# Second pair of token tiles: down projections as 2x2x2 steps of seven products, with stored weight operands

**Profiler page.** How to read it: one execution, slowest core, us unless ns; L and a number is a source line. 1 busy time by engine, 2 the same in 40 slices (tenths; PEclk the granted TensorE clock), 3 DMA queues, 4 the chain that set the end, 5 groups by cost and what they waited for, 6 DMA issues and landing times.

```text
span 706.8 us, 10153 instructions
## 1 busy us (share of the span) xinstructions
PE 693.5 (98%) x3698; PEld 575.8 (81%) x3698; DVE 448.2 (63%) x685; ACT 312.9 (44%) x554; POOL 398.9 (56%) x399
## 2 busy tenths in 40 slices
PE   8989999999999999999999999999999999999997
PEld 7868788888888888877888888888888888888786
DVE  6795365646756574678655365856576566758864
ACT  4577834425254334435487642334243423523330
POOL 4678586575563765445548776554663646423341
PEclk9999999999999999999999999999999999999999
DMA  7115320511101021202046341107103410433683
GB/s 245 38 60 201 130 90 31 179 47 73 60 31 59 31 67 41 72 1 104 31 150 238 125 175 52 42 28 268 60 31 82 187 60 31 156 112 132 234 294 116
DMA packets 21905, 73.55 MB, mean 104 GB/s; under 512 B 2784, under 2 KB 2784, under 8 KB 18912
## 3 DMA queue, kind: packets, MB, share of 16 engines
q1 hardware_dynamic: 21856, 72.89, 29.3%
HBM read 55.06 MB, written 17.83 MB: 103 GB/s over the span
## 4 chain that ended last, share of the span: by engine, by line
PE 91%; DVE 5%; POOL 2%; ACT 1%; issue 1%; POOLq 0%; DVEq 0%; ACTq 0%
PE bank L1260 28%; PE bank L1261 28%; PE bank L1262 28%; PE bank L1424 2%; PE bank L1279 1%; POOL wop_lo L481 1%; DVE xt_lo L950 1%; PE bank L1375 1%; PE bank L1433 1%; PE bank L1386 1%; PE bank L1267 1%; DVE xb_lo L1170 1%; ACT f L666 1%; DVE g L1180 0%; DVE f L1147 0%
## 5 line engine op out<-in xcount | busy, mean ns | idle before, releaser
L469 POOL TENSOR_TENSOR wop_lo<-raw,wop_hi 128x512 fp32r<-128x512 f32 x80 | 84.2, 1053 | 143.6 <-ACT wop_hi L577 141.2
L1260 PE MATMUL bank<-xt_hi,wop_hi 128*128 128x512 f32 x352 | 137.4, 390 | 2.4 <-DVE xt_lo L950 1.7
L1262 PE MATMUL bank<-xt_hi,wop_lo 128*128 128x512 f32 x352 | 137.0, 389 | 0.0
L1261 PE MATMUL bank<-xt_lo,wop_hi 128*128 128x512 f32 x352 | 136.9, 389 | 0.0
L1147 DVE TENSOR_TENSOR f<-f,bank 128x512 f32<-128x512 f32 x112 | 77.0, 688 | 72.1 <-PE bank L1262 72.1
L1260 PE MATMUL bank<-xb_hi,wop_hi 128*128 128x512 f32 x272 | 107.5, 395 | 2.9 <-DVE hb L1029 1.4
L1261 PE MATMUL bank<-xb_lo,wop_hi 128*128 128x512 f32 x272 | 105.9, 389 | 0.0
L1262 PE MATMUL bank<-xb_hi,wop_lo 128*128 128x512 f32 x272 | 105.9, 389 | 0.0
L469 POOL TENSOR_TENSOR wop_lo<-wsum,wop_hi 128x512 fp32r<-128x512 f32 x80 | 102.8, 1307 | 0.0
L1262 PE MATMUL bank<-h_hi,wd_lo 128*128 128x512 f32 x256 | 99.6, 389 | 0.0
L1260 PE MATMUL bank<-h_hi,wd_hi 128*128 128x512 f32 x256 | 99.6, 389 | 0.0
(11 more groups left out here) (122 smaller groups left out, 1154.8 us busy)
## 6 DMA issues: line engine op xcount, KB each, us to landing
raw<-in_w_in SPq DMA_DIRECT2D x40, 512.0 KB, 3.8
raw_down<-in_w_down SPq DMA_DIRECT2D x16, 512.0 KB, 3.4
q_dram<-rb SPq DMA_DIRECT2D x4, 1024.0 KB, 4.9
ra<-q_dram SPq DMA_DIRECT2D x4, 1024.0 KB, 7.2
ra<-u_dram SPq DMA_DIRECT2D x4, 1024.0 KB, 4.9
y_dram<-ra SPq DMA_DIRECT2D x3, 1024.0 KB, 10.0
f<-in_x SPq DMA_DIRECT2D x8, 256.0 KB, 7.2
raw<-in_w_v SPq DMA_DIRECT2D x4, 512.0 KB, 4.9
```

The source lines that it names most:

```text
L469: pool.tensor_tensor(wop(wop_lo, gamma, op, ops), src, f32(wop(wop_hi, gamma, op, ops)), ALU.subtract)\
L1260: pe.matmul(out, w[0], a[0], start=first, stop=False, skip_group_check=onto)
L1261: pe.matmul(out, w[0], a[1], start=False, stop=False, skip_group_check=onto)
L1262: return pe.matmul(out, w[1], a[0], start=False, stop=last, skip_group_check=onto)
```

**Old kernel.**

| | before |
|---|---|
| median of 3 runs | 708.09 us (707.95 to 708.3) |
| profiled execution | 708.63 us |
| its span in the profile | 706.8 us |
| TensorE busy | 693.5 us (98%), 3698 matmuls |
| VectorE busy | 448.2 us (63%) |
| GpSimd busy | 398.9 us (56%) |
| ScalarE busy | 312.9 us (44%) |
| bytes moved by DMA | 73.55 MB, 104 GB/s |
| chain that ended last | PE 91%, DVE 5%, POOL 2%, ACT 1% |

**Computes.**

```python
xn = _layernorm(x, axis=-1)
# linear attention branch
q = elu(heads(xn @ Wqk + bqk)); k = q
v = silu(xn @ Wv + bv); u = silu(xn @ Wu + bu)
kv = einsum('bhnd,bhne->bhde', k, v)
out = einsum('bhnd,bhde->bhne', q, kv)
s = (u * (layernorm(out) * ln_g + ln_b)) @ Wo + bo
# gated feed-forward branch
gated = silu(xn @ w_gate.T) * (xn @ w_up.T)
g = silu(gated @ w_down.T)
return x + s * g
```

**Patch.** In the first pair each group's weight operands (hi and lo of the seven blocks, 1792 KB) are stored to DRAM once made, and the second pair reads them back in place of the raw weights; GpSimd and ScalarE make no group weights in the second pair. Of its eight down projections the first seven become a 2x2x2 step of seven products for each of two groups of 128 output columns. Their weight operands come from the first pair as well: per step it stores the three plain blocks and four sums of w_down. The second pair forms four sums of h (T1 to T4) on GpSimd, splits them, and adds product by product to f; f then holds intermediate sums, which four subtractions (`f_finish`) resolve before the last, plain down projection. The second half of such a projection, with the attention products and transposes, moves behind the third product of the up group. `sums`, `h_parts` and `drained` are only semaphore counts, `p1` is merged into `u2`.

```diff
+        ops_dram = scratch("ops_dram", (NG, 2, P, SLOT))
+        wd_dram = scratch("wd_dram", (2, P, 2 * TILE))
+        seven_dram = scratch("seven_dram", (NCP - 1, P, 2, N_PROD, OP))
...
+        PART_OPS = ((A11, 2, 0), (S1, 2, 2), (S3, 2, 4), (A22, 1, 6))
...
+            def store_ops(gamma):
+                for n in range(4):
+                    sp.wait_ge(w_split, splits(ring(gamma), n + 1))
+                    for lo, tensor in enumerate((wop_hi, wop_lo)):
+                        sp.dma_start(part_in_dram(gamma, lo, n), f32(part_of(tensor, gamma, n)))\
+                          .then_inc(ops_stored[gamma % 2], 16)
+            def load_ops(gamma, which=(1, 0, 3, 2)):
                 if gamma > LAST:
                     return
+                j = gamma % NG
+                for n in which:
+                    if j == K0 + 1 or j == K0 and n == 3:
+                        sp.wait_ge(v_ready, 2 * NB * 2)
+                    else:
+                        sp.wait_ge(prod_done, prods(gamma - (1 if j == K0 else 2), (5, 4, 7, 6)[n]))
+                    if j <= K0 + 1:
+                        sp.wait_ge(ops_stored[(NG - 1 - j) % 2], 16 * 8 * (NG // 2))
+                    for lo, tensor in enumerate((wop_hi, wop_lo)):
+                        sp.dma_start(f32(part_of(tensor, gamma, n)), part_in_dram(j, lo, n))\
+                          .then_inc(ops_loaded[j % 2][n], 16)
...
+            def store_wd(c):
+                sp.wait_ge(d_split, 2 * (c + 1))
+                for lo in range(2):
+                    if c == NCP - 1:
+                        sp.dma_start(wd_dram[lo], f32(wd[:, 2 * lo * TILE:2 * (lo + 1) * TILE])).then_inc(wd_stored, 16)
+                        continue
+                    sp.dma_start(seven_dram[c][:, lo, A11, :], f32(wd_plain(lo, 0)[:, 0:OP])).then_inc(wd_stored, 16)
+                    sp.dma_start(seven_dram[c][:, lo, A12:A22 + 1, :].rearrange("p a n -> p (a n)"),
+                                 f32(wd_plain(lo, 1))).then_inc(wd_stored, 16)
+            def store_ds(c):
+                sp.wait_ge(ds_split, 2 * (c + 1))
+                for lo, tensors in enumerate((xb_hi, xb_lo)):
+                    sp.dma_start(seven_dram[c][:, lo, S1:S4 + 1, :].rearrange("p a n -> p (a n)"), f32(ds_stage(tensors)))\
+                      .then_inc(ds_stored, 16)
+            def load_sevens(c, g_, first, last):
+                columns = slice(g_ * P, (g_ + 1) * P)
+                if first == A11 and last == S4:
+                    sp.dma_start(f32(wd[:, 0:2 * N_PROD * P]).rearrange("p (a n) -> p a n", n=P),
+                                 seven_dram[c].rearrange("p l a n -> p (l a) n")[:, :, columns]).then_inc(wd_loaded, 16)
+                    return
+                for lo in range(2):
+                    sp.dma_start(f32(wd_sevens()[:, lo, first:last + 1, :]), seven_dram[c][:, lo, first:last + 1, columns])\
+                      .then_inc(wd_loaded, 16)
+            def load_wd(c):
+                sp.wait_ge(f_ready, sums(NCP + c, 0))
+                if c == NCP - 1:
+                    for lo in range(2):
+                        sp.dma_start(f32(wd[:, 2 * lo * TILE:2 * (lo + 1) * TILE]), wd_dram[lo]).then_inc(wd_loaded, 16)
+                    return
+                if c == 0:
+                    sp.wait_ge(wd_stored, 64 * (NCP - 1) + 32)
+                    sp.wait_ge(ds_stored, 32 * (NCP - 1))
+                load_sevens(c, 0, A11, S4)
+            def load_wd_second(c):
+                sp.wait_ge(f_ready, sums(NCP + c, 4))
+                load_sevens(c, 1, A11, A11)
+                load_sevens(c, 1, S1, S3)
+                sp.wait_ge(f_ready, sums(NCP + c, N_PROD))
+                load_sevens(c, 1, A12, A22)
+                load_sevens(c, 1, S4, S4)
...
+            def next_weights(gamma):
+                if gamma < NG:
+                    load_raw(gamma)
+                    store_ops(gamma - 2)
+                else:
+                    load_ops(gamma)
...
                     if c < NCP - 1:
-                        load_raw(gate(p, c + 1))
-                        load_raw(up(p, c + 1))
+                        next_weights(gate(p, c + 1))
+                    if p == 0 and c < NCP - 1:
+                        next_weights(up(p, c + 1))
+                        store_wd(c)
+                        store_ds(c)
+                        load_down(c + 1)
                     elif p == 0:
+                        store_ops(gate(0, c))
+                        store_ops(up(0, c))
                         load_wv_again()
-                        load_raw(group(1, K0))
+                        load_ops(group(1, K0), (1, 0))
                         sp.wait_ge(c22_done, up(0, c) + 1)
                         load_bv()
-                        load_raw(group(1, K0 + 1))
-                    load_down(NCP * p + c + 1)
+                        load_ops(group(1, K0), (3, 2))
+                        load_ops(group(1, K0 + 1))
+                        store_wd(c)
+                        load_wd(0)
+                    elif c >= 1:
+                        load_wd_second(c - 1)
+                        load_wd(c)
...
+            def down_sums(c):
+                a11, a21 = raw_down[:, 0, 0:OP], raw_down[:, 0, OP:2 * OP]
+                a12, a22 = raw_down[:, 1, 0:OP], raw_down[:, 1, OP:2 * OP]
+                pool.wait_ge(d_loaded, 16 * (c + 1))
+                pool.wait_ge(w_split, splits(ring(gate(0, c + 1)), 3))
+                pool.tensor_tensor(wsum[:, 0, :], a21, a22, ALU.add).then_inc(ds_sum, 1)
+                pool.tensor_tensor(wsum[:, 2, :], a11, a21, ALU.subtract).then_inc(ds_sum, 1)
+                pool.wait_ge(ds_sum, 4 * c + 1)
+                pool.tensor_tensor(wsum[:, 1, :], wsum[:, 0, :], a11, ALU.subtract).then_inc(ds_sum, 1)
+                pool.wait_ge(ds_sum, 4 * c + 3)
+                pool.tensor_tensor(wsum[:, 3, :], wsum[:, 1, :], a12, ALU.subtract).then_inc(ds_sum, 1)
+            def down_sum_los(c):
+                for n in range(2):
+                    pool.wait_ge(ds_hi, 2 * c + n + 1)
+                    half_ = slice(n * TILE, (n + 1) * TILE)
+                    pool.tensor_tensor(ds_stage(xb_lo)[:, half_], wsum[:, 2 * n:2 * n + 2, :].rearrange("p a n -> p (a n)"),
+                                       f32(ds_stage(xb_hi)[:, half_]), ALU.subtract).then_inc(ds_split, 1)
+            def h_sums(C):
+                c = C - NCP
+                b11, b12, b21, b22 = (hb[:, i, :] for i in (BLOCK_11, BLOCK_12, BLOCK_21, BLOCK_22))
+                pool.wait_ge(h_done, 3 * C + 3)
+                pool.wait_ge(h_split, h_parts(C, 2))
+                pool.tensor_tensor(h_sum(T1), b12, b11, ALU.subtract).then_inc(ht_sum, 1)
+                pool.wait_ge(ht_sum, 4 * c + 1)
+                pool.tensor_tensor(h_sum(T3), b22, b12, ALU.subtract).then_inc(ht_sum, 1)
+                pool.wait_ge(ht_sum, 4 * c + 2)
+                pool.tensor_tensor(h_sum(T2), b22, h_sum(T1), ALU.subtract).then_inc(ht_sum, 1)
+                pool.wait_ge(h_split, h_parts(C, 3))
+                pool.wait_ge(ht_sum, 4 * c + 3)
+                pool.tensor_tensor(h_sum(T4), h_sum(T2), b21, ALU.subtract).then_inc(ht_sum, 1)
+            def h_sum_los(C):
+                for n, op in enumerate(H_SUMS):
+                    pool.wait_ge(ht_hi, 4 * (C - NCP) + n + 1)
+                    pool.tensor_tensor(h_operand(1, op), h_sum(op), f32(h_operand(0, op)), ALU.subtract).then_inc(ht_split, 1)
...
+            for c in range(NCP):
+                if c % 2 == 1:
+                    power(NT + c // 2)
+                if c < NCP - 1:
+                    h_sums(NCP + c)
+                    h_sum_los(NCP + c)
...
+                    if gamma in (K0, K0 + 1):
+                        act.wait_ge(v_ready, 2 * NB)
                     else:
                         act.wait_ge(prod_done, prods(gamma - 2, n))
+                        act.wait_ge(ops_stored[gamma % 2], 16 * 8 * (gamma // 2))
...
+            def f_add_seven(C, g_):
+                c11, c12_, c21_, c22_ = (f[:, n, :] for n in (g_, NK + g_, 2 + g_, NK + 2 + g_))
+                for n, (b, dst, first) in enumerate(((0, c22_, True), (2, c22_, False), (3, c22_, False), (1, c22_, False),
+                                                     (0, c11, True), (2, c12_, True), (3, c21_, True))):
+                    dve.wait_ge(f_ready, sums(C, 7 * g_ + n + 1))
+                    if C == NCP and first:
+                        dve.tensor_copy(dst, bank[4 + b][:, :]).then_inc(f_added, 1)
+                    else:
+                        dve.wait_ge(f_added, sums(C, 7 * g_ + n) if not first else sums(C, 0))
+                        dve.tensor_tensor(dst, dst, bank[4 + b][:, :], ALU.add).then_inc(f_added, 1)
+            def f_finish():
+                dve.wait_ge(f_added, sums(2 * NCP - 1, 0))
+                for g_ in range(2):
```

(183 more changed lines are left out.)

113 lines of the change are left out of this document (69 added, 44 removed).

**Estimate beforehand.** TensorE, busy for all of 30.00 us in a step, was taken to bound the kernel. 708.1 - 9.4 saved + 4.0 for stalls and late weights = 702.7 us, range 698.5 to 710; faster 0.72.

**Effect.** The edit cost 2.8% of the run time.

The changed kernel takes 728.76 us (median of 4 runs, 725.56 to 730.52) against 708.19 us: ratio 1.0283, interval 1.025 to 1.0316. The profiled execution took 730.52 us and spans 728.7 us, 21.9 us more than before.

A forecast was written before the change was run, and what follows sets the result against it.

The forecast's parts named there:

- The saving: Down projections of the second pair: 42 matmuls in place of 48, seven steps, 9.4 us saved on TensorE's path.
- the term for the pauses: Seven-product steps of the second pair: an estimated 0.5 us of TensorE stall per step, 3.5 us in all.
- the 0.5 us for everything else: Outside the seven steps: 0.5 us allowed for late weights.
- Token sums: Second pair, after an up group: h's last block 1.4 us late, then GpSimd; 9.2 us against 10.1 us of matmuls.
- Second half of the down operands: Second pair: 384 KB, needed 4.0 us after release, must land in time; 256 KB took 2.0 us, 512 KB 3.4 us.
- The strongest way to the other side: Operand reads queue behind 1.8 MB of gate weights, 2 us late in each of seven steps: 713 us; slower 0.20.
- GpSimd should hold that: First pair: GpSimd's four weight sums and two low halves, about 5.6 us per step, fit beside 17.2 of 30 us busy.

**Why the prediction was wrong.**

The prediction took 9.4 us for 42 matmuls fewer on TensorE's path, gave back 4.0 us for new pauses and came to 702.7 us, faster. The kernel took 728.76 us. The saving is real; the term for the pauses, 0.5 us a step, was mis-sized by far: 2.8 us a step were lost. So was the 0.5 us for everything else, where the first pair, the attention sums and the end lost 11.8 us.

**Main cause.** In the seven-product steps of the second pair TensorE waits for operands that other engines and SyncE's in-order queue hand over too late: the token sums of h, about 1 us late in each of seven steps, and the second half of the down operands, some 3 us late in two of them and followed once by half clock. With SyncE's wait for a store of y to land moved later in its queue, and the token sums left out, the kernel took 713.59 us (1.0070 of the kernel before, where the full change has 1.0283). That removes 15.2 of the 20.6 us that the change lost; in the profiled executions 14.3 us of it lie in the six steps from the second to the seventh. (Leaving the sums out is a probe and not a mend: the result needs them.)

**The saving, borne out in the main.** Six matmuls of 0.227 us fewer per step are 1.36 us. With those two causes gone, the six steps from the second to the seventh were 5.9 us shorter than before the change, out of 6 x 1.36 = 8.2 us. Most of the missing 2.3 us are short late starts, 0.03 to 0.33 us and 0.11 us for the matmul after it, at the second half of the down operands in each step.

**Half a microsecond of pause per step, wrong.** In the six steps the full change lost 8.4 us where it should have saved 8.2, so 16.6 us were lost there, 2.8 us a step. In these six steps the profile lists 5.3 us of waits for token sums and 5.8 us for the second half of the down operands; half clock took some 1.7 us more, and the rest is the part of each stop that this list leaves out and the short late starts. Two terms made most of it:

- *Token sums.* For the chain up to the first sum that TensorE wants, T3, the prediction had h's last block 1.4 us after the up group's end and six operations of 1.3 us on GpSimd, 9.2 us with no hand-offs, against 10.1 us of matmuls. In the trace the block came 2.7 us after, because VectorE had other products and low halves ahead of it and did them in order; the first sum took 1.68 us in place of 1.30; hand-offs added some 0.3 us. T3 was ready after 11.2 us. A margin of 0.9 us on a chain of eight operations on two engines was no margin. T3's low half needs neither the sums T2 and T4 nor T1's low half, which stand ahead of it in GpSimd's queue and took 3.8 us; no run tried another order. The sum that took 1.68 us began at 493.94 us, while VectorE's h_lo (two SBUF inputs, 493.78 to 494.47) was still running. By the Trainium skill, SBUF — State Buffer, section "Who interferes with whom", a VectorE instruction with two SBUF inputs contends with a GpSimd instruction that reads SBUF, and the one that comes second waits; the 0.38 us agrees, though no run moved the one away from the other.
- *Second half of the down operands.* The prediction set 4.0 us of matmuls against landing times of 2.0 to 3.4 us. It left out when the reads are issued. Ahead of the two long pauses SyncE's queue had stood 8.1 and 7.4 us in a wait for a y store to land, then issued eight reads of the next gate weights and eight of the down operands at some 0.5 us each; before the first pause the down reads alone took 4.15 us to issue. With that wait moved behind them, and no byte fewer, the waits for these operands fell from 5.8 us to 0.3 us and the kernel took 722.56 us. The Trainium skill, DMA: Bandwidth & Descriptors, section "Issuing engines are not separate DMA queues", calls the sequencer's time to initiate a DMA usually small relative to the DMA. Here one issue took 0.5 us against a median landing time of 2.7 us for the transfers of that buffer, but eight in a row took 4.15 us, so for a row of small pieces the measurement decides otherwise.

**The strongest way to the other side, right in kind.** It was that these reads come late in every step, 2 us each, 713 us in all. They came late in five of the six steps, by 0.2 to 0.3 us in three and about 3 us in two, and the two long ones behind a wait in the issuing queue and not behind bytes: with that wait moved, the same bytes made no long pause. With stored group operands but plain down projections, 149 of the 160 MB, the kernel took 712.06 us and TensorE was busy for all of 220 us in the first pair at 235 GB/s.

**Half clock, left out.** After the pause of 2.7 us at 510 us TensorE ran nine matmuls at a granted clock of 0.50 (1.2 GHz), eight of them 0.43 us each: some 1.7 us more. After the pause of 2.9 us at 580 us it did not. The prediction priced a pause at its own length.

**"GpSimd should hold that" in the first pair, wrong.** The prediction put the sums of w_down that GpSimd makes there, 5.6 us a step, at no cost. The first pair ended 5.3 us later. GpSimd was not full (25.75 of 30 us busy), but ScalarE rounds the sums of w_down ahead of h and stood waiting for GpSimd's sums in the first step. The chain of waits there:

```profile
102.39 0.70 POOL wsum L670
...
103.17 0.76 POOL wsum L672
...
103.94 0.64 ACT xb_hi L831
104.58 0.53 ACT h_hi L986
...
105.74 1.78 DVE hb L1323
107.52 1.15 DVE h_lo L1327
108.67 0.61 DVE hb L1264
```

VectorE's product of two SBUF blocks took 1.78 us in it, where GpSimd's two operations of the same time took 3.08 us; 0.7 and 2.6 us are usual. Without the sums of w_down (in the kernel with stored operands alone) the first pair lost nothing. Rounding h first did not mend it: that kernel took 744.67 us. Its longest pause (3.5 us) came as a store that took 7.96 us to land kept a weight buffer from being refilled, and two of 3.0 us as the sums' low halves held up GpSimd's queue. How the first pair would best be ordered stays open.

**Attention sums of the second pair, left out.** The stretch that holds them lost 4.5 us. There a run of 128 short matmuls stopped for 2.7 us with no semaphore to wait for, and half clock followed. The windows of the changed kernel, two stretches from 410 us:

```profile
410.00:414.00 4.00, 1.30 (x124) 1.16 (x125) 0.69 (x1) 0.78 (x2) 0.00 (x0) 1.00 0.90 256
414.00:418.00 4.00, 4.00 (x37) 3.19 (x24) 1.14 (x4) 0.60 (x1) 0.00 (x0) 0.60 0.40 111
```

The pause is there with stored operands and plain down projections as well (2.5 us), so it comes with the stored operands and not with the seven products. A fetch of instructions fell into the gap at 411.34 us. With plain down projections one began at 405.25 us, 0.3 us ahead of the gap, and took 1.5 us. That such fetches wait behind the reads is argued, not shown, and the cause stays open.

**The last step and the end, left out.** They lost 3.7 us. With stored operands, plain down projections and the attention products in their old place nothing was lost there, so it comes with the seven products or with the new place of the attention products. The trace has four subtractions on VectorE (`f_finish`) just before the last up group's sums, and the attention products and the load of y behind them come later against the up group than before. The chain of waits goes through that load:

```profile
657.73 4.95 DMA ra<-y_dram
```

TensorE then stopped for 1.3 and 0.7 us. With the y wait moved, the load took 7.31 us and the stops were 1.3 and 2.4 us. No run took the load and the subtractions apart.

**What to carry to other kernels.**

When matmuls are taken off a TensorE that never waits, list every operand that the shorter form adds and trace its chain from the producer's queue position, not from its data: what stands ahead of it in each engine's queue, SyncE's issues of some 0.5 us and its waits included. A margin under a microsecond on a chain of eight operations was a pause in every step here. In the first pair 235 GB/s of loads and stores held TensorE up nowhere; the order of one wait in one queue was worth 6 us.

**What was not expected of the hardware.**

A pause of about 3 us can cost half as much again: after one of 2.7 us the granted clock fell to 0.50 and nine matmuls took some 1.7 us more, while after one of 2.9 us in the same execution it stayed at 1.00. And TensorE stopped inside a run of short matmuls without a semaphore wait, for 2.7 us beside transfers at 256 GB/s and, with plain down projections, for 2.5 us at 242 GB/s. The kernel before, at 246 GB/s in its own attention sums, did not, so the rate alone does not tell them apart. First the kernel before, then the one with plain down projections and stored operands:

```profile
404.00:408.00 4.00, 4.00 (x141) 3.23 (x140) 2.05 (x6) 2.46 (x5) 3.92 (x6) 1.00 0.75 246
405.00:409.00 4.00, 1.49 (x114) 1.30 (x101) 0.73 (x2) 0.63 (x1) 0.00 (x0) 1.00 0.72 242
```
